# Heads at 64 rows each in the scores and maxima of a perceiver block

## The edit

The eight heads of one half of the width (o = 0 or 1) get rows 64o to 64o+63 of `KS` and `QS`: 16 high, 16 high, 16 with the maximum, 16 low. A score matmul contracts 64 rows and moves 64 columns (one head's queries), once for each row half and head. A maxima matmul contracts 64 rows, has one head's 64 queries as its output rows, and two row halves and two output halves go to the array behind each other. The keys are written to a DRAM scratch `k_rows` (4 stores a batch) and read back by head (6 loads a batch, in place of 24 copies between SBUF tiles). The queries are loaded in 6 transfers a batch in place of 1. The queries lose their two half-zero copies, and their scale goes into the weights. GpSimd clears the 16 maximum rows of `QS` once a batch. The order of the uses is written out slot by slot.

```diff
+HS = NH // NC
+NB_R = 3
+ROWS = 64
+
+
+def v(u):
+    return [("V", u)]
+
+
+def k(o, g):
+    return [("K", o, g)]
+
+
+def b(i, g):
+
+    return [("B", o, i, g) for o in range(NC)]
+
+
+def r():
+    return [("R", o) for o in range(NC)]
+
+
+def key_side_slots():
+
+    return [v(0) + v(1),
+            v(2) + v(3),
+            b(0, 0) + v(4),
+            b(0, 1) + v(5),
+            b(0, 2) + v(6),
+            b(1, 0) + b(1, 1) + k(0, 0),
+            b(1, 2) + k(0, 1),
+            b(2, 0) + b(2, 1) + k(0, 2),
+            b(2, 2) + k(0, 3),
+            b(3, 0) + b(3, 1) + k(1, 0),
+            b(3, 2) + r(),
+            k(1, 1),
+            k(1, 2) + k(1, 3)]
+
+
+PLAN = key_side_slots()
+USES = [u for slot in PLAN for u in slot] + [("M",)]
...
-    q_rows = nc.dram_tensor("q_rows", (96, NPAIR, NB * P), F16, kind="Internal").ap()
+    q_rows = nc.dram_tensor("q_rows", (NC, 2, P, TOK), F16, kind="Internal").ap()
+    k_rows = nc.dram_tensor("k_rows", (2, NC, 2, P, NKEY), F16, kind="Internal").ap()
...
-                for p in range(NPAIR):
-                    o, r = p // 4, 32 * (p % 4)
+                for o in range(NC):
+                    sp.wait_ge(q_hi, NQ * (o + 1))
+                    sp.dma_start(q_rows[o, 0, :, :], qh[:, o, :]).then_inc(q_out, 16)
                     sp.wait_ge(q_lo, NQ * (o + 1))
-                    sp.wait_ge(q_hi, NQ * (o + 1))
-                    for blk, src in ((0, qh), (1, ql), (2, qh)):
-                        sp.dma_start(q_rows[32 * blk:32 * blk + 32, p, :],
-                                     src[r:r + 32, o, :, :].rearrange("p b t -> p (b t)")).then_inc(q_out, 16)
+                    sp.dma_start(q_rows[o, 1, :, :], ql[:, o, :]).then_inc(q_out, 16)
                 sp.wait_ge(c_in, 16 * 6)
-                sp.wait_ge(q_out, 16 * 3 * NPAIR)
+                sp.wait_ge(q_out, 16 * 2 * NC)
...
-                        dve.tensor_scalar(qf[:, k % 2, :, 0, :], ps_q[k % 4][:, :].rearrange("p (b t) -> p b t", t=TQ),
-                                          bq_c[:, o:o + 1], halfq[:, 0:1], ALU.add, ALU.mult).then_inc(q_f0, 1)
-                        if k >= 1:
-                            low(k - 1)
-                low(NC * NQ - 1)
+                        w = slice(512 * n, 512 * n + 512)
+                        dve.wait_ge(q_hi, o * NQ + n + 1)
+                        dve.scalar_tensor_tensor(ql[:, o, w], ps_q[(o * NQ + n) % 4][:, :], bqs[:, o:o + 1], qh[:, o, w],
+                                                 ALU.add, ALU.subtract).then_inc(q_lo, 1)
...
-                        act.activation(qf[:, k % 2, :, 1, :], ps_q[k % 4][:, :].rearrange("p (b t) -> p b t", t=TQ),
-                                       ACT.Identity, bias=bqs[:, o:o + 1], scale=halfq[:, 1:2]).then_inc(q_f1, 1)
-                        act.wait_ge(q_f1, k + 1)
-                        act.copy(qh[:, o, 8 * n:8 * n + 8, :],
-                                 qf[:, k % 2, :, :, :].rearrange("p b h t -> p b (h t)")).then_inc(q_hi, 1)
+                        act.activation(qh[:, o, 512 * n:512 * n + 512], ps_q[k % 4][:, :], ACT.Identity,
+                                       bias=bqs[:, o:o + 1]).then_inc(q_hi, 1)
...
-        KS = [sb(f"KS{i}", [P, NPAIR, KPAD], F16) for i in range(2)]
+        KS = [sb(f"KS{i}", [P, HS, KPAD], F16) for i in range(2)]
         V = [sb(f"V{i}", [P, KT, D], F32) for i in range(2)]
-        QS = [sb(f"QS{i}", [P, NPAIR, P], F16) for i in range(2)]
+        QS = [sb(f"QS{i}", [P, HS, TQ], F16) for i in range(2)]
...
                 def load_rows(q):
 
+                    for o in range(NC):
+                        if q.back >= 2:
+
+                            sp.wait_ge(ks_full[o][q.par], 16 * NB_R * q.half)
+                        sp.wait_ge(k_high, q.total(COUNT["K"], NG * (o + 1)))
+                        sp.dma_start(k_rows[q.par, o, 0, :, :], Kh[:, o, 0:NKEY]).then_inc(k_out[o], 16)
+                        sp.wait_ge(out_ring["K"], q.total(COUNT["K"], NG * (o + 1)))
+                        sp.dma_start(k_rows[q.par, o, 1, :, :], Kl[:, o, 0:NKEY]).then_inc(k_out[o], 16)
                     if q.back >= 2:
 
                         sp.wait_ge(scored, (q.n - 1) * 2 * KT)
-                    sp.dma_start(QS[q.par][0:96, :, :],
-                                 q_rows[:, :, bass.ds(q.n * P, P)]).then_inc(qs_full[q.par], 16)
                     for o in range(NC):
-                        sp.wait_ge(k_high, q.total(COUNT["K"], NG * (o + 1)))
-                        for p in range(4 * o, 4 * o + 4):
-                            r = 32 * (p % 4)
-                            for blk in (0, 1):
-                                sp.dma_start(KS[q.par][32 * blk:32 * blk + 32, p, 0:NKEY],
-                                             Kh[r:r + 32, o, 0:NKEY]).then_inc(ks_full[o][q.par], 16)
-                        sp.wait_ge(out_ring["K"], q.total(COUNT["K"], NG * (o + 1)))
-                        for p in range(4 * o, 4 * o + 4):
-                            r = 32 * (p % 4)
-                            sp.dma_start(KS[q.par][64:96, p, 0:NKEY],
-                                         Kl[r:r + 32, o, 0:NKEY]).then_inc(ks_full[o][q.par], 16)
+                        sp.wait_ge(k_out[o], 32 * (q.n + 1))
+                        for blk, low in ((0, 0), (1, 0), (3, 1)):
+                            at = ROWS * o + DK * blk
+                            sp.dma_start(KS[q.par][at:at + DK, :, 0:NKEY],
+                                         k_rows[q.par, o, low, :, :].rearrange("(s d) k -> d s k", d=DK)
+                                         ).then_inc(ks_full[o][q.par], 16)
+                    for o in range(NC):
+                        for blk, low in ((0, 0), (1, 1), (3, 0)):
+                            at = ROWS * o + DK * blk
+                            sp.dma_start(QS[q.par][at:at + DK, :, :],
+                                         q_rows[o, low, :, q.n * TQ:q.n * TQ + TQ].rearrange("(s d) t -> d s t", d=DK)
+                                         ).then_inc(qs_full[q.par], 16)
...
+                    if n + 2 < NB:
+                        pool.wait_ge(scored, (n + 1) * 2 * KT)
+                        pool.wait_ge(acc_done, (n + 1) * (KT - 1))
+                        pool.wait_ge(rows_set, NC * (n + 2))
+                        clear(n % 2)
+                        pool.wait_ge(rows_set, NC * (n + 3))
...
-                            act.wait_ge(ks_full[o][1 - q.par], 16 * 12 * (q.half + q.par))
+                            act.wait_ge(k_out[o], 32 * q.n)
...
-                        if q.back < 2:
-                            dve.wait_ge(rows_set, 2)
-                        dve.tensor_copy(QS[q.par][96:98, :, :],
-                                        bank[96:98, :].bitcast(F16).rearrange("p (a k) -> p a k", a=NPAIR)
-                                        ).then_inc(out_ring["M"], 1)
+                        for o in range(NC):
+                            at = ROWS * o + 32
+                            dve.tensor_copy(QS[q.par][at:at + 2, :, :],
+                                            bank[at:at + 2, 0:256].bitcast(F16).rearrange("p (a k) -> p a k", a=HS)
+                                            ).then_inc(out_ring["M"], 1)
...
-                        p, g = a
-                        if p % 4 == 0 and g == 0:
-
-                            pe.wait_ge(ks_full[p // 4][q.par], 16 * 12 * (q.half + 1))
-                            pe.wait_ge(qs_full[q.par], 16 * (q.half + 1))
-                        last = pe.matmul(bank[:, :], QS[q.par][0:96, p, :], KS[q.par][0:96, p, 512 * g:512 * g + 512],
-                                         start=True, stop=True)
+                        _, i, g = a
+                        if i == 0 and g == 0:
+
+                            for o in range(NC):
+                                pe.wait_ge(ks_full[o][q.par], 16 * NB_R * (q.half + 1))
+                            pe.wait_ge(qs_full[q.par], 16 * 2 * NB_R * (q.half + 1))
+                            pe.wait_ge(k_rows_set[q.par], 2)
+                            pe.wait_ge(rows_set, 2 * max(2, q.n + 1))
+                        for c in range(2):
+                            for o in range(NC):
+                                at = slice(ROWS * o, ROWS * o + ROWS)
+                                last = pe.matmul(ring[ring_slot(q, n + o)][ROWS * c:ROWS * c + ROWS, :],
+                                                 QS[q.par][at, 2 * i + c, :], KS[q.par][at, 2 * i + c, 512 * g:512 * g + 512],
+                                                 start=True, stop=True)
+                                if c == 1:
+                                    last.then_inc(in_ring["B"], 1)
+                        return
                     elif kind == "R":
-                        h, = a
-                        for i in range(4):
-                            last = pe.matmul(bank[:, KLAST * i:KLAST * i + KLAST], QS[q.par][0:96, 4 * h + i, :],
```

(126 more changed lines are left out.)

7 lines of the change are left out of this document (removed).

## The program it belongs to

```python
def _L0_xattn_ref(Q, K, V, W_Q, b_Q, W_K, b_K, W_V, b_V, W_O, b_O):
    q = _split_heads(Q @ W_Q + b_Q)
    k = _split_heads(K @ W_K + b_K)
    v = _split_heads(V @ W_V + b_V)
    scores = jnp.einsum('bhqd,bhkd->bhqk', q, k) * inv_sqrt_dk
    weights = jax.nn.softmax(scores, axis=-1)
    out = jnp.einsum('bhqk,bhkd->bhqd', weights, v)
    combined = out.transpose(0, 2, 1, 3).reshape(B, S, D_MODEL)
    return combined @ W_O + b_O

x = x + _L0_xattn_ref(_layernorm(x), ctx_1024, ctx_1024, ...)
x = x + _L0_attn_ref(_layernorm(x), ...)
x = x + _L0_ffn_ref(_layernorm(x), ...)
```

## Where the time went without the edit

| What | us |
|---|---|
| median of 3 runs | 1845.89 (1843.81 to 1846.12) |
| profiled execution, its own time | 1841.85 |
| its span | 1840.1 |
| TensorE busy | 1615.4 (88%) |
| VectorE busy | 1377.3 (75%) |
| GpSimd busy | 1005.6 (55%) |
| ScalarE busy | 976.5 (53%) |
| query stores issued, first to last | 37.97 to 64.92 |
| one maximum over 512 keys on VectorE (768 of them), mean | 0.680 |

### One profiled run, no edit

The page is one execution under the profiler, slowest core; times in us unless marked ns, Lnnn a source line. Parts: engine busy times, 40 slices in busy tenths (PEclk is TensorE's granted clock), DMA queues, the critical chain, the costliest instruction groups (busy, mean ns, idle before and its releaser), DMA issues. The chain is left out here.

```text
span 1840.1 us, 41903 instructions
## 1 busy us (share of the span) xinstructions
PE 1615.4 (88%) x17404; PEld 1117.9 (61%) x17404; DVE 1377.3 (75%) x2339; ACT 976.5 (53%) x1721; POOL 1005.6 (55%) x484
## 2 busy tenths in 40 slices
PE   4489999999999999999999999999946388888887
PEld 2256666666666666666666666666624277777766
DVE  6468777877877787877787787778786678877872
ACT  4246666656656666665665666666522244444442
POOL 0437766777776777776677777677774011110110
PEclk9799999999999999999999999999966699999999
DMA  5653344443334444334444333442312000000000
GB/s 172 159 168 96 95 113 116 113 133 96 95 105 117 113 114 121 96 95 115 114 115 130 96 95 103 116 116 69 82 32 69 1 3 4 7 6 7 6 6 12
DMA packets 82221, 157.25 MB, mean 85 GB/s; under 512 B 39504, under 2 KB 47968, under 8 KB 81264
## 3 DMA queue, kind: packets, MB, share of 16 engines
q1 hardware_dynamic: 82032, 154.57, 30.9%
HBM read 67.43 MB, written 8.39 MB: 41 GB/s over the span
## 5 line engine op out<-in xcount | busy, mean ns | idle before, releaser
L519 POOL TENSOR_TENSOR acc<-acc,PR 128x1024 f32<-128x1024 f32 (+1 forms) x352 | 862.0, 2449 | 176.3 <-ACT PR L581 144.1
L581 ACT ACTIVATE PR<-sc 128x512 f32<-128x512 f32 (+1 forms) x832 | 451.2, 597 | 179.8 <-PE sc L818 172.5
L632 DVE TENSOR_REDUCE mx<-ring 128x1 f32<-128x512 f32 x768 | 480.5, 680 | 7.4 <-PE ring L793 7.2
L793 PE MATMUL ring<-KS,QS 96*128 96x512 f16 x768 | 269.6, 384 | 19.6 <-DVE mx L632 17.1
L832 PE MATMUL out_ps<-PR,V 128*32 128x128 f32 x6656 | 277.2, 280 | 4.0 <-issue 3.9
L818 PE MATMUL sc<-QS,KS 128*128 128x128 f16 (+1 forms) x3328 | 256.3, 220 | 27.6 <-DVE QS L655 26.9
L559 ACT ACTIVATE Kh<-ring,bk_c 128x512 f16<-128x512 f32 (+1 forms) x256 | 152.0, 595 | 232.3 <-PE ring L771 232.3
L818 PEld LDWEIGHTS sc<-QS,KS 128*128 128x128 f16 (+1 forms) x3328 | 220.0, 99 | 81.4 <-DVE QS L655 33.4
L627 DVE SCALAR_TENSOR_TENSOR Kl<-ring,bk_c,Kh 128x512 f16<-128x512 f32 (+1 forms) x256 | 159.2, 633 | 115.4 <-ACT Kh L559 113.1
L612 DVE TENSOR_TENSOR cTl<-ctx_w,cTh 128x1024 f16<-128x1024 f32 x120 | 173.9, 1449 | 87.8 <-ACT cTh L541 87.8
L784 PE MATMUL ring<-wvh,cTh 128*128 128x256 f16 (+1 forms) x832 | 228.6, 275 | 1.6 <-DVE Kl L627 1.6
(11 more groups left out here) (177 smaller groups left out, 2054.9 us busy)
## 6 DMA issues: line engine op xcount, KB each, us to landing
ctx_w<-in_ctx_T SPq DMA_DIRECT2D x32, 1601.0 KB, 7.0
KS<-Kh SPq DMA_DIRECT2D x512, 100.1 KB, 2.2
KS<-Kl SPq DMA_DIRECT2D x256, 100.1 KB, 2.2
QS<-q_rows SPq DMA_DIRECT2D x32, 192.0 KB, 3.1
q_rows<-qh SPq DMA_DIRECT2D x16, 256.0 KB, 4.8
xN<-in_x SPq DMA_DIRECT2D x4, 512.0 KB, 5.5
q_rows<-ql SPq DMA_DIRECT2D x8, 256.0 KB, 4.9
out_dram<-res SPq DMA_DIRECT2D x8, 256.0 KB, 2.1
```

The source lines that it names most:

```text
L519: pool.tensor_tensor(a, a, PR[p_buf(b, t)][0:r, :], ALU.add).then_inc(acc_done, 1)
L581: act.activation(PR[p_buf(b, t)][0:m, 512 * (j % 2):512 * (j % 2) + 512], sc[j % SC][0:m, :], ACT.Exp).then_inc(exped, 1)
L632: dve.tensor_reduce(mx[:, p, g:g + 1], bank[:, :], AX.X, ALU.max).then_inc(out_ring["B"], 1)
L793: last = pe.matmul(bank[:, :], QS[q.par][0:96, p, :], KS[q.par][0:96, p, 512 * g:512 * g + 512], start=True, stop=True)
```

## On the chip

The kernel now needs 35.2% more time.

The changed kernel takes 2493.83 us (median of 4 runs, 2491.44 to 2494.5) against 1844.85 us before (median of 4 runs, 1840.92 to 1846.12): a ratio of 1.352, 95% interval 1.3497 to 1.3544. It is 649 us slower.

The account below looks back on a forecast made before the run. TensorE was taken to bound the batch loop, busy 144.67 of 150 us. Terms summed to -0.4 us a batch, -13 us over 32, and setup -20: 1846 to 1813 us; predicted 1812, 8 in 10 between 1745 and 1875.

Parts of the forecast that it names:

- The wait for the keys: Batch loop, before the first maximum: keys go to DRAM and back, a wait of 0 to 3 us, counted as +1 us.
- TensorE's own work: TensorE in the batch loop: savings on maxima and scores, less added changes of tiling: -2.6, -1.5 and +1.7 us a batch.
- -2.6 for the maxima: Maxima products, 24 costing 5.3 us a batch: four 64x64 products side by side halve that, 2.6 us less.
- -1.5 for the scores: Scores, 13 times a batch: two row halves at once save 2.9 us, half counted for extra weight loads, 1.5 us.
- +1.7 for changes of tiling: TensorE in the batch loop: some 25 more changes of tiling at 0.07 us each add 1.7 us a batch.
- VectorE as the limit in the bunched slots: Six slots of the batch loop: 24 maxima of 0.68 us, bunched with the keys, make VectorE the limit, +1 us.
- Setup, -20 us: Before attention: four plain query stores end near 45 us, not 65, and two half-zero query copies go; about 20 us saved.
- The strongest way to a slower time: Every batch: DRAM round trip ends 3 us late and scores gain nothing; about 3.5 us more a batch, 1905 us.

## Review

### Why the prediction was wrong

The prediction was 1812 us, in a range of 1745 to 1875; the kernel took 2494 us. The main cause is the width of the key loads. They bring 2.46 MB a batch into SBUF in six transfers that each write 16 partitions, at some 96 GB/s, so that the last lands 25.7 us after the first was issued, while TensorE wants them, and the small query loads behind them, after 8.4. TensorE waits 18.9 us a batch. With 128 partitions per transfer, the same bytes and the same trip through DRAM the kernel took 2045.2 us: the width costs 449 of the 649 us. With the loads left out it took 1856.9 us, so even loads of full width cost another 188 us, and 12 us are the rest. With 32 or 64 partitions it took 2203.5 and 2201.9 us, with 16 partitions and no DRAM read of the keys 2509.6 us; so the DRAM scratch is not what makes the narrow loads slow.

- **The wait for the keys, "0 to 3 us", counted as 1: the term that was mis-sized.** It measured 18.9 us. The prediction named the round trip through DRAM and that both halves must land before the first maximum, but gave the time that the bytes themselves take no term. The transfers of before wrote 32 partitions each, 100 KB, and landed in 2.2 us. A transfer form that the trace doesn't contain (16 partitions, 400 KB) had no row to be priced from, and should have widened the range by far. With 128 partitions per transfer a wait of 4.8 us stayed, still above the 3 us that the forecast allowed.
- **The clock, not counted.** After each wait TensorE had half its clock for 5.3 us (granted clock 0.50). It costs about 2.1 us a batch, an estimate: the step is 20.12 us longer than without key loads, 18.9 of it are the wait, and the waits for VectorE are 0.9 shorter (3.7 against 4.57 us). With 128 partitions per transfer the wait was only 4.45 us in the step looked at, and the 5.0 us behind it also had a granted clock of 0.50.
- **TensorE's own work, -2.6 for the maxima, -1.5 for the scores, +1.7 for changes of tiling, so -2.4 us a batch: right in its sum.** Without key loads the step had 2.24 us less of TensorE work (38.42 to 36.18). The maxima gave 1.92 and the scores 1.25, each with its changes of tiling in it; keys and V, the same matmuls as before, cost 1.10 more. Sixteen score matmuls of 64 columns take 0.34 us to the next start in place of 0.45 for eight of 128.
- **VectorE as the limit in the bunched slots, "1 us": too small.** Without key loads its waits rose from 1.42 to 4.57 us a step, 3.15 more than before. This alone outweighs what the tiling gains, so that the loop is longer (1309.5 against 1283.0 us) even without a single key load. The place was the one that the prediction named, at a third of its size; that the bunching of the maxima brings the waits is argued, as no run changed the order alone.
- **Setup, -20 us: not refuted, but lost to the wait for the first keys.** The query stores were issued by 41.5 us in place of 65. When there were no key loads the first scores started 8.6 us sooner than before (103.4 against 112.0 us), and that kernel waits 8.3 us for GpSimd to clear `KS`, which the experiment added; without this wait some 17 us would be saved, an estimate. In the changed kernel the first scores start 5.4 us later than before (117.4), as its first maxima wait 22.0 us for their keys.
- **The strongest way to a slower time, 1905 us:** the right side and the right place (the round trip of the keys is late), at 3 us a batch in place of 18.9. Its own sum doesn't come out: 3.5 us more a batch, 32 times, on top of 1813 us gives 1925. Both figures lie above the stated range.

The sum of what was measured closes: a step is 60.87 us in the changed kernel and 40.75 without key loads; 31 steps of 20.12 us and a start that is 14.0 us later make 638 us, and the two kernels differ by 637. In short, the change shortens the work of the engine that limits the loop, and puts a transfer that is slower than the loop's slack in front of it.

### What to carry to other kernels

When a change moves data into another layout by DMA, look at how many partitions each transfer writes before its bytes: 16 partitions per transfer moved 113 GB/s here and 128 moved 365, from the same source in pieces of the same size. Compare the time until the last load lands with the slack between the moment when the buffer comes free and its first use, and count more than the bytes: at 365 GB/s they need 6.7 us of a slack of 8.4, yet the last load landed after 11.0 us and TensorE waited 4.8. The clock's recovery comes on top, behind a short wait as behind a long one. And an engine that is bound at 96% has a neighbour at 80%: work taken from the first can show up as waits for the second unless the second gets less to do too.

### What the runs showed of the hardware

- Loads of 400 KB in pieces of 3202 bytes: the kernel took 2494 us with 16 partitions per transfer, 2203.5 with 32, 2201.9 with 64, 2045 with 128. 32 and 64 are alike within 0.1%. With no store in flight the loads moved 113, 208, 202 and 365 GB/s.
- With 16 partitions the DMA engines show a share of 1.05 at 113 GB/s, with 128 a share of 0.99 at 365 GB/s: the busy share of the DMA says nothing of the rate that is reached.
- Transfers to rows 0 to 63 and 64 to 127 in flight at once from two issuing engines moved hardly more than from one (2487.2 against 2493.8 us).
- After 18.9 us of idle TensorE ran at 1.2 GHz for 5.3 us; in the run with 128 partitions, after 4.45 us of idle, the granted clock was 0.50 over the 5.0 us that followed.
- Sixteen matmuls of 64 rows and 64 columns in two row halves took 0.34 us to the next start, one change of tiling in it; four maxima matmuls of 512 columns on four quarters of the array took 0.34 us, where two of the old form took 0.44.
